# Four-layer graph network on 8 cores: the last layer as P + A2 Q, with one hop of 256 columns

**Profiler page.** One profiled execution on the slowest core, in us unless ns is written; L12 is line 12 of the kernel. 1 busy time (PEld: TensorE's weight loads), 2 busy tenths in 40 slices (PEclk: granted clock), 3 DMA queues, 4 the chain that ended last, 5 costly groups with the idle time before them and its releaser, 6 DMA issues.

```text
span 111.3 us, 2532 instructions; the slowest of 8 cores (109.7 to 111.3 us)
## 1 busy us (share of the span) xinstructions
PE 105.3 (95%) x796; PEld 99.2 (89%) x796; DVE 84.7 (76%) x263; ACT 76.6 (69%) x214; POOL 48.0 (43%) x89
## 2 busy tenths in 40 slices
...
DMA packets 2505, 3.09 MB, mean 28 GB/s; under 512 B 539, under 2 KB 1980, under 8 KB 2492
## 3 DMA queue, kind: packets, MB, share of 16 engines
...
## 4 chain that ended last, share of the span: by engine, by line
PE 80%; DVE 6%; DMA 5%; POOL 3%; ACT 2%; issue 2%; SPq 0%; POOLq 0%; ACTq 0%
PE psum L809 16%; PE psum L832 8%; PE psum L827 8%; PE psum L828 8%; PE psum L816 8%; PE psum L1004 7%; PE psum L802 7%; PE psum L1091 6%; PE psum L822 5%; DMA adj_nat<-adj 5%; PE psum L1058 2%; PE psum L842 1%; PE psum L1034 1%; DVE both_lo L408 1%; DVE y L457 1%
## 5 line engine op out<-in xcount | busy, mean ns | idle before, releaser
L382 POOL TENSOR_TENSOR state_lo<-state,state_hi 128x256 fp32r<-128x256 f32 x20 | 14.8, 746 | 26.2 <-ACT state_hi L692 26.1
L827 PE MATMUL psum<-m_hi,gate_hi 128*128 128x256 f32 x60 | 19.8, 332 | 0.0
L363 POOL TENSOR_TENSOR rstd<-var_eps,minus_half 128x2 f32<-128x2 f32 x16 | 11.5, 722 | 15.6 <-DVE var_eps L450 15.0
L832 PE MATMUL psum<-m_lo,gate_hi 128*128 128x256 f32 x60 | 16.8, 287 | 0.1
L828 PE MATMUL psum<-m_hi,gate_lo 128*128 128x256 f32 x60 | 16.7, 280 | 0.0
L705 ACT ACTIVATE r_gate<-psum,gate_b 128x256 f32<-128x256 f32 x20 | 9.5, 473 | 3.7 <-PE psum L832 3.6
L1004 PE MATMUL psum<-rh,gate_u 128*128 128x256 f32 x40 | 11.9, 380 | 0.0
L827 PEld LDWEIGHTS psum<-m_hi,gate_hi 128*128 128x128 f32 x60 | 11.3, 189 | 0.4
L828 PEld LDWEIGHTS psum<-m_hi,gate_lo 128*128 128x128 f32 x60 | 11.3, 189 | 0.3
L832 PEld LDWEIGHTS psum<-m_lo,gate_hi 128*128 128x128 f32 x60 | 11.2, 188 | 0.3 <-DVE m_lo L408 0.3
L700 ACT ACTIVATE m_hi<-psum 128x256 fp32r<-128x256 f32 x20 | 7.7, 386 | 5.2 <-PE psum L816 4.8
...
## 6 DMA issues: line engine op xcount, KB each, us to landing
...
```

Source lines behind the costliest of these rows:

```text
L363: pool.tensor_tensor(rstd[layer][g], var_eps[layer][g], minus_half[:], ALU.pow).then_inc(rstd_set[layer], 1)
L382: pool.tensor_tensor(state_lo[g], state[g], state_hi[g].bitcast(F32), ALU.subtract).then_inc(state_lo_set, 1)
L827: pe.matmul(out, gate_hi[:, which, :], v_hi, start=start, stop=False, skip_group_check=True)
L832: return pe.matmul(out, gate_hi[:, which, :], v_lo, start=False, stop=False, skip_group_check=True)
```

**Old kernel.**

| | before |
|---|---|
| median of 3 runs | 113.13 us (112.58 to 114.06) |
| profiled execution, its own time | 113.13 us |
| its span, slowest core (all cores 109.7 to 111.3) | 111.3 us |
| TensorE busy in the span | 105.3 us (95%) |
| VectorE busy | 84.7 us (76%) |
| ScalarE busy | 76.6 us (69%) |
| GpSimd busy | 48.0 us (43%) |
| granted TensorE clock, all cores | 0.999 to 1.000 |
| share of TensorE in the chain that ended last | 80% |

**Task.**

```python
def _L3_gnn_ref(x_1, adj0, adj1, weight_1):      # adj0 = adj1 = adj, CONV_ORDER = 3
    def _chebyshev(adj, x, order):
        # X[..., k] = adj^(k+1) @ x
        def step(carry, _):
            nxt = jnp.einsum('ij,bjc->bic', adj, carry)
            return (nxt, nxt)
        _, xs = lax.scan(step, x, None, length=order)
        return jnp.moveaxis(xs, 0, -1)
    parts = [x_1[..., None], _chebyshev(adj0, x_1, CONV_ORDER), _chebyshev(adj1, x_1, CONV_ORDER)]
    x_all = jnp.concatenate(parts, axis=3)
    return jnp.einsum('bnik,iok->bno', x_all, weight_1)
```

**Patch.** The last layer is computed as P + A^2 Q with P = h W0 + (A h) W1 and Q = h W2 + (A h) W3. The weights are laid in the order W0, W2, W1, W3, so that `cheb3[:, 0:2]` acts on h and `cheb3[:, 2:4]` on A h. One hop of 256 columns (A h) is left per graph. For graphs 0 to 2 the weights for P and Q are applied in one fp32 product of 256 columns per tile; graph 3 makes Q in a bank of its own. Q is copied by ScalarE, and A^2 Q is added to P in fp32 with the transposed square, which is now kept whole (`adj2_tr`) and not split. The third power and its splits go, `hop3_c` and `hop_c` too. All four strings of turns are laid anew, in the earlier layers too. The end of the tensor string is shown, before and after.

```diff
-    w4:3.3 w5:3.3@3 w4_low:3.3 power2@4 back:2@0 w34:3.3 u5:3.3 turn2:1@2 attend_t0:0@6 attend_t1:0 column:1@7
-    turn:3.4@2 row:1@1 var:1@5 adj:3.4@6 adj_low:3.4 turn2:2@7 u3:3.4@5 w4:3.4 w4_low:3.4 w5:3.4@2 column:2@4 w34:3.4
-    u5:3.4 var:2@7 hop3:0@4 back_kept:3@2 turn3:0@6 back:3@0 hop3_low:0 row:2@6 hop3_c:0@1 attend_t0:1@7 attend_t1:1
-    out3:0@6 turn2:3@0 out3_hops:0 column:3@3 out3_c:0 row:3@7 var:3@0 attend_t0:2@5 attend_t1:2 turn3:1@3 hop3:1@1
-    hop3_low:1 hop3_c:1@5 out3:1@3 out3_hops:1 out3_c:1 turn3:2@2 attend_t0:3@4 attend_t1:3 hop3:2@7 hop3_low:2
-    hop3_c:2@4 out3:2@2 out3_hops:2 out3_c:2 turn3:3@5 hop3:3@4 hop3_low:3 out3:3.0@7 out3:3.1@1 hop3_c:3@6 out3_hops:3
-    out3_c:3.1 out3_c:3.0
...
+    w34:0.4 u5:0.4 adj:1.3@6 adj_low:1.3 u3:1.3@5 u3:3.1@3 turn:2.3@4 w4:3.1 w4_low:3.1 back:0@1 w4:1.3 adj:2.3@7
+    adj_low:2.3 w34:3.1 w4_low:1.3 w5:1.3@2 w5:3.1@6 u5:3.1 w34:1.3 u3:2.3@4 w4:2.3 w4_low:2.3 u5:1.3 w5:2.3@3
+    turn:3.2@7 w34:2.3 turn2:0@6 u5:2.3 adj:3.2@2 adj_low:3.2 u3:3.2@1 turn:1.4@7 column:0@4 w4:3.2 w4_low:3.2 adj:1.4@6
+    turn:2.4@3 adj_low:1.4 var:0@5 w34:3.2 w5:3.2@4 u5:3.2 row:0@1 u3:1.4@0 w4:1.4 w4_low:1.4 adj:2.4@7 w5:1.4@3
+    adj_low:2.4 w34:1.4 turn:3.3@1 u5:1.4 u3:2.4@5 w4:2.4 w4_low:2.4 adj:3.3@0 adj_low:3.3 w5:2.4@2 back:1@7 w34:2.4
+    u5:2.4 u3:3.3@6 w4:3.3 w4_low:3.3 w5:3.3@3 attend_t0:0@0 w34:3.3 u5:3.3 back:2@5 turn2:1@7 attend_t1:0 column:1@7
+    turn:3.4@5 row:1@1 var:1@6 adj:3.4@7 adj_low:3.4 u3:3.4@6 turn2:2@0 w4:3.4 w4_low:3.4 w5:3.4@7 column:2@0 w34:3.4
+    u5:3.4 var:2@1 turn3:0@4 back_kept:3@0 hop3:0@5 back:3@2 hop3_low:0 row:2@0 out3:0@3 attend_t0:1@4 attend_t1:1
+    turn2:3@7 out3_hops:0 column:3@7 attend_t0:2@5 var:3@4 attend_t1:2 turn3:1@0 row:3@2 hop3:1@4 hop3_low:1 out3:1@1
+    out3_hops:1 out3_c:0 turn3:2@6 attend_t0:3@7 hop3:2@5 hop3_low:2 attend_t1:3 out3:2@6 out3_hops:2 out3_c:1 out3_c:2
+    turn3:3@2 hop3:3@0 hop3_low:3 out3:3.1@7 q3:3@5 q3_hops:3 out3:3.0@4 out3_hops:3 out3_c:3.1 out3_c:3.0
...
-        both_tr_hi, both_tr_lo = sb("both_tr_hi", [P, NT, 2 * N], F32R), sb("both_tr_lo", [P, NT, 2 * N], F32R)
+        adj_tr_hi, adj_tr_lo = sb("adj_tr_hi", [P, NT, N], F32R), sb("adj_tr_lo", [P, NT, N], F32R)
         adj_nat_hi, adj_nat_lo, adj2_hi, adj2_lo = both_hi[:, :, 0:N], both_lo[:, :, 0:N], both_hi[:, :, N:2 * N], both_lo[:, :, N:2 * N]
-        adj_tr_hi, adj_tr_lo, adj2_tr_hi, adj2_tr_lo = (
-            both_tr_hi[:, :, 0:N], both_tr_lo[:, :, 0:N], both_tr_hi[:, :, N:2 * N], both_tr_lo[:, :, N:2 * N])
-        adj2 = sb("adj2", [P, NT, N])
-        adj3_tr_hi, adj3_tr_lo = sb("adj3_tr_hi", [P, NT, N], F32R), sb("adj3_tr_lo", [P, NT, N], F32R)
+        adj2, adj2_tr = sb("adj2", [P, NT, N]), sb("adj2_tr", [P, NT, N])
...
-        hops3, hop_c = each("hops3", 2 * N), each("hop_c")
+        hops3, q3_nodes = each("hops3"), each("q3_nodes")
...
+        q3_sums = [g for name, g, k in tensor_turns if name == ("q3_hops" if g == LAST else "out3_hops")]
+
+        def out3_tile(g, t):
+
+            return bank("out3", g, t)[:, 0:P] if g == LAST else bank("out3", g)[:, t * N:t * N + P]
...
                 def result_step(g, k):
                     dve.wait_ge(out3_sum, at("out3_c", g, k))
-                    mine = tiles(x3[g], k) if g == LAST else x3[g]
-                    dve.tensor_tensor(mine, bank("out3", g, k)[:, 0:P] if g == LAST else bank("out3", g)[:, 0:N], mine, ALU.add).then_inc(result_set, 1)
+                    if g == LAST:
+                        dve.tensor_tensor(tiles(x3[g], k), out3_tile(g, k), tiles(x3[g], k), ALU.add).then_inc(result_set, 1)
+                    else:
+                        both = bank("out3", g).rearrange("p (t s) -> p t s", t=NT)[:, :, 0:P]
+                        mine = x3[g].rearrange("p (t s) -> p t s", t=NT)
+                        dve.tensor_tensor(mine, both, mine, ALU.add).then_inc(result_set, 1)
...
+                def power1_copy(g, k):
+                    act.wait_ge(power_sum[1], 1)
+                    act.activation(adj2_tr[:], bank("power1").rearrange("p (t n) -> p t n", t=NT), ACT.Copy).then_inc(adj2_tr_set, 1)
...
                 def hops3_step(g, k):
                     act.wait_ge(hop3_sum, at("hop3_low", g))
-                    act.activation(hops3[g], bank("hop3", g), ACT.Copy).then_inc(hops3_set, 1)
-
-                def hop_c_step(g, k):
-                    act.wait_ge(hop3_c_sum, at("hop3_c", g))
-                    act.activation(hop_c[g], bank("hop3_c", g)[:, 0:N], ACT.Copy).then_inc(hop_c_set, 1)
+                    act.activation(hops3[g], bank("hop3", g)[:, 0:N], ACT.Copy).then_inc(hops3_set, 1)
+
+                def q_step(g, k):
+                    act.wait_ge(q3_sum, q3_sums.index(g) + 1)
+                    if g == LAST:
+                        act.activation(q3_nodes[g], bank("q3", g)[:, 0:N], ACT.Copy).then_inc(q3_set, 1)
+                    else:
+                        act.activation(q3_nodes[g].rearrange("p (t s) -> p t s", t=NT), bank("out3", g).rearrange("p (t s) -> p t s", t=NT)[:, :, P:N],
+                                       ACT.Copy).then_inc(q3_set, 1)
...
-                def power2(g, k):
-                    out = take("power2", 0, 0, power_lo_set[2], 1)
-                    pe.wait_ge(adj_t_lo_set, NT)
-                    pe.wait_ge(power_lo_set[0], NT)
-                    node_product(out, adj2_hi, adj_tr_hi, True)
-                    node_product(out, adj2_hi, adj_tr_lo, False)
-                    node_product(out, adj2_lo, adj_tr_hi, False).then_inc(power_sum[2], 1)
...
                 def hop3(g, k):
-                    out = take("hop3", g, k, hops3_set, at("hops3", g))
-                    pe.wait_ge(power_lo_set[1], 1)
+                    out = take("hop3", g, k, hops3_set, at("hops3", g))[:, 0:N]
+                    pe.wait_ge(adj_t_lo_set, NT)
                     pe.wait_ge(h3_hi_set, at("h3_hi", g))
-                    hop_high(out, h3_hi[g], both_tr_hi, both_tr_lo, True)
+                    hop_high(out, h3_hi[g], adj_tr_hi, adj_tr_lo, True)
 
                 def hop3_low(g, k):
                     pe.wait_ge(h3_lo_set, at("h3_lo", g))
-                    hop_low(bank("hop3", g), h3_lo[g], both_tr_hi).then_inc(hop3_sum, 1)
-
-                def hop3_c(g, k):
-                    out = take("hop3_c", g, k, hop_c_set, at("hop_c", g))[:, 0:N]
-                    pe.wait_ge(power_lo_set[2], 1)
-                    pe.wait_ge(h3_lo_set, at("h3_lo", g))
-                    hop_high(out, h3_hi[g], adj3_tr_hi, adj3_tr_lo, True)
-                    hop_low(out, h3_lo[g], adj3_tr_hi).then_inc(hop3_c_sum, 1)
-
-                def out3_tile(g, t):
-
-                    return bank("out3", g, t)[:, 0:P] if g == LAST else tiles(bank("out3", g), t)
-
-                def out3_weight(g, t, source, j, start):
-
-                    return pe.matmul(out3_tile(g, t), tiles(source, t), cheb3[:, j, :], start=start, stop=False, skip_group_check=True)
-
-                def out3(g, k):
-                    take("out3", g, k, result_set, at("result", g, k))
+                    hop_low(bank("hop3", g)[:, 0:N], h3_lo[g], adj_tr_hi).then_inc(hop3_sum, 1)
+
+                def q3(g, k):
+                    out = take("q3", g, k, q3_set, at("q", g))
                     pe.wait_ge(cheb3_set, 2)
                     pe.wait_ge(h3_turned_set, at("h3_turned", g))
-                    for t in ((k,) if g == LAST else range(NT)):
-                        out3_weight(g, t, h3_turned[g], 0, t == 0 or g == LAST)
+                    by_weight(out, h3_turned[g], cheb3[:, 1, :], True)
+
+                def q3_hops(g, k):
+                    pe.wait_ge(hops3_set, at("hops3", g))
+                    by_weight(bank("q3", g), hops3[g], cheb3[:, 3, :], False).then_inc(q3_sum, 1)
+
+                def out3(g, k):
+                    out = take("out3", g, k, result_set, at("result", g, k))
+                    pe.wait_ge(cheb3_set, 2)
+                    pe.wait_ge(h3_turned_set, at("h3_turned", g))
+                    if g == LAST:
+                        pe.matmul(out[:, 0:P], tiles(h3_turned[g], k), cheb3[:, 0, :], start=True, stop=False, skip_group_check=True)
+                    else:
+                        for t in range(NT):
+                            pe.matmul(tiles(out, t, N), tiles(h3_turned[g], t), cheb3[:, 0:2, :], start=t == 0, stop=False, skip_group_check=True)
 
                 def out3_hops(g, k):
                     pe.wait_ge(hops3_set, at("hops3", g))
-                    for j in range(2):
+                    if g == LAST:
                         for t in range(NT):
-                            out3_weight(g, t, hops3[g][:, j * N:(j + 1) * N], 1 + j, False)
+                            pe.matmul(out3_tile(g, t), tiles(hops3[g], t), cheb3[:, 2, :], start=False, stop=False, skip_group_check=True)
+                    else:
+                        for t in range(NT):
```

(92 more changed lines are left out.)

40 lines of the change are left out of this document (6 added, 34 removed).

**Forecast.** TensorE was taken to bound the kernel through the recurrence and at the end, with graph 3's own chain of small steps in the last third. The terms summed as 113.1 - 1.0 - 0.9 - 0.3 = 110.9 us, range 109.5 to 112.4.

**Outcome.** The edit saved 1.0% of the run time.

The changed kernel took 112.01 us as a median of 4 runs (111.81 to 112.20) beside 113.00 for the kernel before: ratio 0.990, 95% interval 0.985 to 0.995. Run again later beside the kernel before it took 112.04 against 112.75, ratio 0.994 (0.991 to 0.997). So it is faster by 0.7 to 1.0 us, under half of the 2.2 us that were forecast, and the change lies within 2%.

What follows compares the result with a forecast made beforehand.

Steps and rivals of the forecast that it cites:

- Removing the third power's products: Twelve TensorE products from 76.80 to 78.22 us, 1.42 us, go; 1.0 us was expected to arrive at the end.
- its own chain sets the pace: Before graph 3's last turn, its small VectorE and ScalarE steps set the pace; products removed for graphs 0 to 2 may only open gaps.
- Products queued ahead of graph 3's last transpose: Graph 3's y is ready at 103.69 us, its turn ends at 104.83; up to 0.9 us of queued products saved.
- graph 3's own products behind it: After graph 3's last turn, 3.88 us of products become 3.39, two serial copies covered by P's products but for 0.2: 0.3 saved.
- The relaid order: Danger: waits in graph 3's chain or the recurrence, exposed copies; 113.5 us, or past 115.4; slower by over 2% 0.04.

**Why the prediction was right in direction and its gain more than twice too large.**

The time ended inside the forecast range (109.5 to 112.4) and on the forecast side, but the gain was 0.7 to 1.0 us and not 2.2, so that it stayed within 2%, an outcome that had been given the same 0.48 as a gain of more than 2%. The main cause of the missing gain is the granted clock of TensorE. Of the cores of the changed kernel 35 of 112 (14 runs) had a mean clock of 0.984 or 0.985, and each of the 14 runs had at least one such core. In the two profiled executions all eight of them fell to half the clock at the same place, late in the recurrence, between 80.8 and 81.4 us, for 3.4 us. The 35 cores took 1.3 us longer than the others (110.15 against 108.86 us), and the time is that of the slowest core. None of 280 cores of the kernel before showed it. With nine products of zeros put where TensorE waits, no core fell and the kernel took 111.37 us against 112.04, although it did more: 0.67 us of the 1.2 to 1.5 that were missing came back. With five of the nine the two runs without a fallen core took 110.94 and 111.11 us, the two with one 112.16 and 112.24.

The forecast's steps, one by one, with the time from the first product of A^2 to the last result of a core at full clock (101.87 us before, 100.17 after):

- **Removing the third power's products would bring 1.0 of their 1.42 us, the rest being lost to waits of graph 3's last step for its own chain.** This step failed, in size and in reason: with them left out alone, in the old order, the last step of the recurrence came 0.4 us earlier and the kernel took 112.36 us against 112.73. TensorE's idle time in the 10 us before that step rose from 0.29 to 1.34 us, and 0.96 of that was a single wait: the transpose that stands behind the removed products in TensorE's queue waited for graph 2's last state, which came from VectorE as late as before (70.5 against 70.6 us after the first product of A^2). VectorE and ScalarE were 96 to 97% busy on the way to it. TensorE at 97% had not been the only full engine, and the products had filled its time while the others worked.
- **From there to graph 3's last layernorm its own chain sets the pace.** This held: 17.75 us before, 17.72 after, while 0.88 us of TensorE's work went and idle time took its place (0.8 us of it in one wait for graph 3's layernorm ahead of its attention).
- **Products queued ahead of graph 3's last transpose, 0.9 us saved, and graph 3's own products behind it, 0.3 us.** The second term held: 0.31 us came, with the hop at 0.76 us, the fp32 products at 0.22 to 0.25 each, and the copies of A h and Q in series hidden. The first was too large by 0.5: the transpose had started 0.76 us after its input was ready, so 0.9 was more than there was, and it now starts 0.40 after it. So 0.36 came: the queue still reached past the moment when the input was ready, and its last 1.8 us are now the A^2 Q products of graphs 1 and 2.
- **The relaid order had no term except as a danger.** It brought the first step of the recurrence (u5) 0.9 us and the last 0.6 us nearer to the first product of A^2. With the old order put back up to there, cores at full clock had a span of 109.56 us against 108.84.
- **The clock had no term.** It took back 1.2 us on the cores that fell, and so on the slowest core.

Together: 0.4 by the removal, 0.6 by the order and 0.67 behind the last layernorm make 1.7 us per core at full clock; 1.2 of it is lost on the cores whose clock falls, and 0.2 comes in the end of the span behind the last result (2.07 against 2.28 us). That leaves 0.7, the difference measured in the larger set of runs. That the time lay inside the range is in part luck: 0.6 us from an order that had no term made up for as much missing from the removal.

What sets the fall off is only half settled. Removing the waits with zeros removed it; but with the old order and the same removal TensorE waited for 1.34 us in that stretch, more than the changed kernel's 0.86, and none of 80 cores fell. In the changed kernel the engine ran little but transposes, products of one to four columns and attention products from 77.3 to 81.1 us, with waits of 0.4 and 0.2 us between. Which of these decides was not tried. The zeros also changed what is fed to the array, not only when it is busy, and fills with other data were not tried.
